# Latent values, their copies and half of a value projection take other places in the order of two attention stages

### Which function is being tuned?

```python
x = x + local_attention(layernorm(x), ...)    # 16 heads, plus 4 latent heads over 64 pooled tokens, mixed by a gate
x = x + cross_attention(layernorm(x), ctx)    # q, k, v = relu(projection); causal softmax; + q; layernorm * gamma + beta
x = x + slot_ffn(layernorm(x), ...)           # not touched here

# local attention, beside the 16 heads
rq, (rk, rv) = x @ rq_w + rq_b, split(pooled @ rkv_w + rkv_b)   # pooled: mean of two tokens
lattn   = softmax(where(chunk earlier than the token, rq @ rk.T / 4, NEG))
lat_out = lattn @ rv                    # "latent values"
remote  = lat_out @ rout_w + rout_b
gate    = sigmoid(local @ gl_w + remote_h @ gr_w)
mixed   = gate * local + (1 - gate) * remote_h

# cross attention
v = relu(ctx @ Wv + bv)                 # project_v (TensorE), bias_v (VectorE), relu_v (ScalarE)
```

### What was edited?

Three orders change; no instruction is added, removed or resized.

In the local attention TensorE does `lat_values(prev)` (16 small matmuls) ahead of `scores_t(prev, 1)` in place of behind it, and ScalarE does `copy_lat_t(prev)`, the copy that `lat_values` reads, ahead of `evac_q(at)`. In the cross attention TensorE does `project_v(at, 1)`, which waits for nothing, ahead of `scores_t(prev, 1)`, and ScalarE does `relu_v(at)` as the last thing of its step, behind the two copies of the next inputs and `evac_av(prev, 0)`.

```diff
@@ local attention, TensorE
                 if at.real:
                     project_v(at, 0)
                 if prev.real:
+                    lat_values(prev)
                     scores_t(prev, 1)
-                if prev.real:
-                    lat_values(prev)
                 if at.real:
                     project_v(at, 1)
@@ local attention, ScalarE
                 if prev.real:
                     copy_max(prev, 1)
+                    copy_lat_t(prev)
                 if at.real:
                     evac_q(at)
-                if prev.real:
-                    copy_lat_t(prev)
                 if prev.real:
                     copy_lat_out(prev)
                     exp(prev, 1)
@@ cross attention, TensorE
                 if prev.real:
                     max_transpose(prev, 1)
+                if at.real:
+                    project_v(at, 1)
+                if prev.real:
                     scores_t(prev, 1)
                 if at.real:
-                    project_v(at, 1)
                     transpose_q(at)
                 if following.real:
                     transpose_x(following)
@@ cross attention, ScalarE
                 if at.real:
                     copy_q_tok(at)
-                    relu_v(at)
                 if following.real:
                     copy_xn(following)
                     copy_ctx(following)
                 if prev.real:
                     evac_av(prev, 0)
+                if at.real:
+                    relu_v(at)
```

### What did one profiled run look like?

One profiled execution on the slowest core, in us unless ns is written; L12 is line 12 of the kernel. 1 busy time (PEld: TensorE's weight loads), 2 busy tenths in 40 slices (PEclk: granted clock), 3 DMA queues, 4 the chain that ended last, 5 costly groups with the idle time before them and its releaser, 6 DMA issues. The chain is left out here.

```text
span 1554.3 us, 55175 instructions
## 1 busy us (share of the span) xinstructions
PE 1451.9 (93%) x21214; PEld 1071.5 (69%) x21214; DVE 1102.0 (71%) x3026; ACT 891.2 (57%) x1542; POOL 871.2 (56%) x1172
## 2 busy tenths in 40 slices
PE   5999999999999999986999999999999669999997
PEld 3777777777777777764777777777777446666664
DVE  5667776767777776653667676767676448898986
ACT  2555555555555555542666666666666327777773
POOL 1455555555554555542577777777777715455453
PEclk8999999999999999998999999999999769999998
DMA  5400000000000000003000000000000000100001
GB/s 154 137 2 1 0 0 0 0 0 0 0 0 0 0 0 0 1 2 118 16 23 13 20 13 20 13 20 13 20 13 8 2 1 21 35 27 34 27 34 41
DMA packets 31205, 32.37 MB, mean 21 GB/s; under 512 B 3937, under 2 KB 29602, under 8 KB 31138
## 3 DMA queue, kind: packets, MB, share of 16 engines
q1 hardware_dynamic: 31138, 31.46, 6.7%
HBM read 23.06 MB, written 8.39 MB: 20 GB/s over the span
## 5 line engine op out<-in xcount | busy, mean ns | idle before, releaser
L994 POOL TENSOR_SCALAR_AFFINE_SELECT a_probs_t<-a_probs_t 128x512 f32<-128x512 f32 x256 | 162.3, 668 | 80.0 <-ACT a_probs_t L676 80.0
L1474 DVE TENSOR_REDUCE c_neg_max<-score_banks 128x8 f32<-128x512 f32 (+1 forms) x128 | 116.6, 953 | 90.2 <-PE score_banks L1247 90.2
L1008 POOL TENSOR_TENSOR a_less<-a_attn,a_remote 128x512 f32<-128x512 f32 x32 | 40.8, 1276 | 227.6 <-DVE a_attn L854 227.6
L1586 POOL TENSOR_SCALAR_AFFINE_SELECT c_probs_t<-c_probs_t 128x512 f32<-128x512 f32 x256 | 154.5, 639 | 13.9 <-ACT c_probs_t L1401 12.5
L676 ACT ACTIVATE a_probs_t<-score_banks 128x2048 f32<-128x2048 f32 x64 | 120.3, 1879 | 28.9 <-PE score_banks L520 28.9
L1401 ACT ACTIVATE c_probs_t<-score_banks 128x2048 f32<-128x2048 f32 x64 | 120.4, 1881 | 25.8 <-PE score_banks L1275 25.8
L362 PE MATMUL side_banks<-a_xn_t,a_w_qk 128*128 128x256 f32 x512 | 133.0, 394 | 1.4 <-ACT a_xn_t L621 1.4
L831 DVE TENSOR_REDUCE a_neg_max<-score_banks 128x8 f32<-128x512 f32 (+1 forms) x128 | 116.4, 951 | 13.9 <-PE score_banks L488 13.9
L362 PEld LDWEIGHTS side_banks<-a_xn_t,a_w_qk 128*128 128x128 f32 x512 | 92.4, 195 | 11.0 <-ACT a_xn_t L621 1.8
L1408 ACT ACTIVATE c_av_t<-side_banks 128x512 f32<-128x512 f32 x64 | 39.2, 612 | 97.7 <-PE side_banks L1291 97.7
L2089 POOL TENSOR_TENSOR r_hn<-rz_t,half_hn 128x256 f32<-128x256 f32 x32 | 23.4, 731 | 124.0 <-ACT rz_t L1921 124.0
(11 more groups left out here) (255 smaller groups left out, 3946.6 us busy)
## 6 DMA issues: line engine op xcount, KB each, us to landing
x_sb<-in_x SPq DMA_DIRECT2D x32, 256.0 KB, 3.0
c_ctx_in<-in_ctx SPq DMA_DIRECT2D x32, 256.0 KB, 2.7
out<-y SPq DMA_DIRECT2D x32, 256.0 KB, 2.1
w_ih<-in_ffn_w_ih SPq DMA_DIRECT2D x1, 768.0 KB, 6.7
w_hh<-in_ffn_w_hh SPq DMA_DIRECT2D x1, 768.0 KB, 7.0
a_raw_qk<-in_attn_qk_w SPq DMA_DIRECT2D x1, 512.0 KB, 3.6
a_raw_cross<-in_xattn_qk_w SPq DMA_DIRECT2D x1, 512.0 KB, 4.4
b_ih<-in_ffn_b_ih SPq DMA_DIRECT2D x1, 384.0 KB, 5.7
```

The source lines that it names most:

```text
L994: nc.gpsimd.affine_select(out=probs, in_=probs, pattern=[[0, 4], [1, 128]], compare_op=ALU.is_ge, fill=0.0, base=-1, channel_multiplier=-1 ...
L1474: ins = nc.vector.tensor_reduce(neg_max[:, tt, :].rearrange("p (i s l) -> p i s l", i=4, s=2)[:, :, :, late], all_scores[:, :, :, 128 * (1 ...
L1586: nc.gpsimd.affine_select(out=heads, in_=heads, pattern=[[0, 4], [1, 128]], compare_op=ALU.is_ge, fill=0.0, base=0, channel_multiplier=-1) ...
```

### What were the times without the change?

| What | Value |
|---|---|
| Median of three runs | 1558.33 us |
| The profiled execution | 1556.06 us, its span 1554.3 us |
| TensorE matmuls busy | 1451.9 us (93%) |
| VectorE busy | 1102.0 us (71%) |
| ScalarE busy | 891.2 us (57%) |
| GpSimd busy | 871.2 us (56%) |
| 100 to 400 us (local attention) | TensorE 296.65 of 300 us, granted clock 1.00 |
| 780 to 1200 us (cross attention) | TensorE 415.13 of 420 us, granted clock 1.00 |
| 1240 to 1554 us (slots) | TensorE 272.88 of 314 us, granted clock 0.93 |

### What was expected?

TensorE was taken to set the pace in both attention stages, the other engines having slack. Cross attention gains 3.7 us over 31 steps, local attention 0: 1558.3 - 3.7 = 1554.6 us, range 1547 to 1562.

### Faster or slower?

Run time stayed within half a per cent, down by 0.44%.

The kernel after takes 1549.64 us (median of five runs, 1548.85 to 1551.46), the kernel before 1556.04 us beside it (1555.01 to 1558.75): 6.4 us less, a ratio of 0.9956 with a 95% interval of 0.9941 to 0.9970. The profiled execution took 1551.46 us, its span is 1549.7 us.

The account below looks back on a forecast made before the run.

Parts of the forecast that it names:

- Faster was the likeliest case: Whole kernel: chance 0.43 of faster by over 0.2%, against 0.36 for within 0.2% and 0.21 for slower.
- The latent copy ends before TensorE needs it: Local attention: the latent copy, in the query copies' place, ends at 421.42, just before TensorE gets there at 421.50.
- The scores move back by about 0.35 us, the exponential comes about 0.45 us earlier: Local attention: scores come about 0.35 us later; the exponential, no longer behind the late latent output copy, some 0.45 us earlier.
- TensorE doesn't wait for it; the output projection hangs on transposes that TensorE itself reaches no sooner: Local attention: the earlier exponential brings TensorE nothing; gain 0, give or take 0.1 us a step.
- the wait for the value bias goes: Cross attention: context transposes lose their 0.17 us wait, worth 0.17 us a step, perhaps 0.3 with the weight load.
- ScalarE's slack there is used up and takes the gain: Cross attention: the attention values' copy ends about 0.4 us later, using up 0.48 us of slack; TensorE hardly comes earlier.
- 0.12 us a step in the cross attention: Cross attention: the gain left once the slack is used up, over 31 steps 3.7 us.
- The way to slower: Cross-attention transposes wait 0.1 us longer for the copy, the local latent copy delays TensorE 0.1 us a step; about 1564.5 us.

### Why was the prediction right in the whole and wrong in where it looked?

The main cause: in the local attention the copy of the transposed mix, which TensorE's output projection waits for, stood last in ScalarE's queue behind the second exponential and started about 0.15 us late in every step (0.84 us behind the start of TensorE's transposes of the mix, where it is 0.69 us now). The change puts TensorE's small matmuls of the latent values ahead of the second transposed scores, so that ScalarE's copy of their result no longer holds that exponential up. It starts 0.53 us earlier, the copy of the mix is no longer late, and the local step goes from 20.95 and 21.16 us to 20.82 and 21.02 us. With the local part alone the kernel took 1550.0 us against 1555.46 us; with the copy of the mix put one place forward in ScalarE's queue, and nothing else changed, it took 1551.27 us against 1556.98 us. With one more ScalarE copy behind that exponential, which holds the copy of the mix back by 0.21 us, the local step grew by 0.23 us.

- **The time.** 1554.6 us was forecast, within 1547 to 1562; 1549.64 us was measured, 6.4 us less than the 1556.04 us beside it, where the forecast had 3.7 us. Faster was the likeliest case, and it came. That the time fell so near is in part luck, as the places of the gain show.
- **The latent copy ends before TensorE needs it: right.** It was to end 0.08 us ahead. It ended at 417.92 us, and the latent values began at 418.04 us after a stop of 0.37 us; the stop at this place had been 0.36 us before. The Trainium skill has a rule for it ("TensorEngine Tiling (Array Packing)", Key Properties): a change of tiling mode drains the engine. The trace agrees: the stop stands where the tile shape changes from 128*128 to 64*32 now, and to 32*128 before.
- **The scores move back by about 0.35 us, the exponential comes about 0.45 us earlier: right in kind, 0.43 and 0.53 us in size.** Counted from the first half of the value projection, the second transposed scores began after 1.06 us and now begin after 1.49 us; the exponential began after 3.46 us and now begins after 2.93 us.
- **"TensorE doesn't wait for it; the output projection hangs on transposes that TensorE itself reaches no sooner", gain 0 in the local attention: wrong, and this is the step that failed.** The projection hangs on ScalarE's copy of those transposes, which the forecast left out, and the copy was late through ScalarE's queue. Before, it started 0.18 us behind the modelled end of the transposes (405.66 against 405.48) and 0.48 us behind the copy ahead of it, the spacing at which ScalarE starts copies of this size back to back; now it starts 0.03 us behind that end, and the projection begins 0.18 us sooner. The new order costs TensorE about 0.05 us a step by itself, for which the forecast had no term, so 0.13 us a step is left, where the forecast had 0, give or take 0.1 us.
- **The cross attention, the wait for the value bias goes: right.** The idle 0.17 us ahead of the context transposes is gone from the trace. They start 3.32 us behind the second transpose of the maxima in place of 3.71 and 3.74 us, about 0.4 us sooner, where 0.17 to 0.3 us was forecast.
- **ScalarE's slack there is used up and takes the gain: right, and shown.** The copy of the attention values was to end about 0.4 us later than before and take TensorE's lead. Counted from the second transpose of the maxima it ends 0.35 us later (6.40 us against 6.06 us), and TensorE's matmuls now stand idle for 0.27 us at it. With the projection moved (and the local attention in its new order) but the relu left in its old place, every cross step took 16.10 us and the kernel 1565.89 us against 1555.46 us; with the relu moved and the projection left, the kernel took 1556.6 us against 1556.98 us. The Trainium skill ("Perfetto Trace Analysis", Optimization Strategies) advises to work on the engines that block the critical path once TensorE is idle waiting for others; these two runs show how a change of TensorE's order alone puts ScalarE's queue on that path.
- **0.12 us a step in the cross attention: mis-sized, 0.05 us measured.** The forecast's own times left at most 0.08 us, from the end of the copy at 968.1 to the 968.18 at which the transposes had started, so the 0.12 us doesn't follow from them. The new step was forecast at about 15.55 us and is 15.59 us; the old one was taken from a single step as 15.67 us, where 15.59 and 15.69 us alternate. So 3.7 us became about 1.4 us by the steps and 0.9 us between the medians (ratio of that part alone 0.9991, interval 0.9981 to 1.0001).
- **The way to slower: not met.** Neither wait it needed came: the latent values found their input ready, and the late copy in the cross attention took back no more than the 0.4 us that had been won.

So the forecast's range held for a reason it didn't have: a gain of 3.7 us booked on the cross attention was about 1 us, and the local attention, booked at nothing, gave the rest (5.5 us alone).

### What carries over to other kernels?

When one engine looks busy all the time, look at the copies it waits for and ask what each began behind: a copy that starts at its own engine's spacing behind the one ahead of it may have been late, even if its row shows no idle time and the wait it causes is a tenth of a microsecond. Then try the cheap move first, which also shows whether it was: one swap in the copying engine's queue gave 5.7 us here, as much as a reorder of two engines in two stages. Before work is moved ahead of a matmul whose result another engine needs, count the other engine's queue from this result to the next thing that comes back; here a relu of 0.52 us in that queue decided between a gain of about 1 us and 10 us lost.

### What did the runs show of the hardware that was not expected?

- ScalarE's instructions overlap in its queue: copies and relus of 128x512 that last 0.59 to 0.64 us start 0.47 to 0.53 us apart, and a copy of 128x640 that lasts 0.74 us holds the next one back by 0.63 us. A chain of them is counted by the spacing, not by the durations. The Trainium skill ("ScalarE: Activation LUTs", What ACT_TABLE_LOAD costs) has 186 ns and 0.833 ns for each element for an activation with immediate scale and bias, and back to back an overlap of about 93 ns; by that 512 elements take an estimated 0.61 us and start an estimated 0.52 us apart. The trace agrees for the durations and for the relu, which reads SBUF (0.52 us); the copies of 128x512 out of PSUM stand closer, 0.47 to 0.48 us.
- Every second step is longer, by 0.1 us in the cross attention and 0.2 us in the local one, with the same instructions. In the local attention the extra time stands at one place, where TensorE waits for VectorE's row maxima ahead of the first transposed scores, 0.51 us in place of 0.33 us; why VectorE is later there in every second step is not shown. In the cross attention 0.07 us of it stands between the values and the first scores, with which TensorE's program for a step begins, so that the turn of the loop may be the cause; this is not shown either. Where TensorE waits for ScalarE by more than that (cross steps of 15.59 and of 16.10 us throughout) the extra time vanishes; where it doesn't, it is paid.

Timeline of the kernel before, local attention, the first transposed scores in two steps:

```profile
416.38 0.98 PEld L514 LDWEIGHTS score_banks<-a_q_f,a_k_z 32*128 32x128 f32 x32 [0.33 <-DVE a_neg_max L831]
...
437.54 0.98 PEld L514 LDWEIGHTS score_banks<-a_q_f,a_k_z 32*128 32x128 f32 x32 [0.51 <-DVE a_neg_max L831]
```
